# Moving the small operations of an inverse root from GpSimd to VectorE, and exchanging the stride of two PSUM evictions

**Profile.** One profiled execution on the slowest core, in us unless ns is written; L12 is line 12 of the kernel. 1 busy time (PEld: TensorE's weight loads), 2 busy tenths in 40 slices (PEclk: granted clock), 3 DMA queues, 4 the chain that ended last, 5 costly groups with the idle time before them and its releaser, 6 DMA issues. The chain is left out here.

```text
span 851.6 us, 27093 instructions
## 1 busy us (share of the span) xinstructions
PE 725.5 (85%) x8836; PEld 587.2 (69%) x8837; DVE 506.7 (60%) x1795; ACT 527.9 (62%) x1016; POOL 365.5 (43%) x446
## 2 busy tenths in 40 slices
PE   8988999732999999999787999986099999999970
PEld 4556667621888888888545687775068888888860
DVE  5778879750555555555374666755345555555545
ACT  4899989501666666666259898752066666666630
POOL 4265886774233333333441035577713333333330
PEclk8799999955999999999989999987589999999995
DMA  7133211121111111111250001111211111111118
GB/s 214 38 86 106 87 50 48 62 71 60 38 49 47 47 47 47 47 47 47 97 195 28 4 11 36 36 45 46 75 36 50 44 50 44 50 44 50 44 35 296
DMA packets 56923, 54.46 MB, mean 64 GB/s; under 512 B 8496, under 2 KB 47408, under 8 KB 56848
## 3 DMA queue, kind: packets, MB, share of 16 engines
q1 hardware_dynamic: 43504, 30.91, 12.9%
q0 software_dynamic: 8640, 18.11, 6.5%
q10 hardware_dynamic: 4704, 4.39, 1.6%
HBM read 29.51 MB, written 23.86 MB: 63 GB/s over the span
## 5 line engine op out<-in xcount | busy, mean ns | idle before, releaser
L1747 POOL DMA_INDIRECT expert_out<-moe_b_out,moe_b_place x71 | 68.1, 959 | 145.4 <-DVE moe_b_out L1903 145.4
L1747 POOL DMA_INDIRECT expert_out<-moe_a_out,moe_a_place x71 | 68.0, 957 | 145.6 <-DVE moe_a_out L1903 145.6
L1779 PE MATMUL wide<-wgu,moe_a_hi 128*128 x284 | 95.4, 417 | 0.0
L1779 PE MATMUL wide<-wgu,moe_b_hi 128*128 x284 | 95.2, 416 | 0.0
L1152 POOL DMA_INDIRECT routed<-stream,lb_place x64 | 62.4, 975 | 44.2 <-issue 15.7
L1795 PE MATMUL wide<-wd,moe_b_hidT 128*128 x568 | 75.3, 276 | 1.3 <-DVE moe_b_out L1903 0.7
L1795 PE MATMUL wide<-wd,moe_a_hidT 128*128 x568 | 75.3, 276 | 1.3 <-DVE moe_a_out L1903 0.7
L403 POOL DMA_INDIRECT routed<-stream,la_place x64 | 62.8, 982 | 23.8 <-issue 16.9
L1795 PEld LDWEIGHTS wide<-wd,moe_b_hidT 128*128 128x128 f32 x568 | 69.0, 192 | 2.0 <-issue 2.0
L1795 PEld LDWEIGHTS wide<-wd,moe_a_hidT 128*128 128x128 f32 x568 | 69.0, 192 | 1.9 <-issue 1.9
L1854 ACT ACTIVATE moe_b_glow<-wide 128x512 f32<-128x512 f32 x71 | 42.6, 600 | 44.7 <-PE wide L1779 44.6
(11 more groups left out here) (285 smaller groups left out, 1781.3 us busy)
## 6 DMA issues: line engine op xcount, KB each, us to landing
moe_a_rows<-routed SPq DMA_DIRECT2D x71, 67.0 KB, 1.8
moe_b_rows<-routed SPq DMA_DIRECT2D x71, 67.0 KB, 1.8
lb_outs<-expert_out SPq DMA_DIRECT2D x8, 512.0 KB, 3.9
stream<-in_x SPq DMA_DIRECT2D x8, 256.0 KB, 6.1
la_stage<-in_wg SPq DMA_DIRECT2D x8, 256.0 KB, 2.7
la_stage<-in_wu SPq DMA_DIRECT2D x8, 256.0 KB, 4.1
wd<-in_wd SPq DMA_DIRECT2D x8, 256.0 KB, 4.6
kept<-stream SPq DMA_DIRECT2D x8, 256.0 KB, 2.5
```

Of the source, the lines that this page charges most:

```text
L1747: pool.indirect_dma_start(d.expert[:, :], bass.IndirectOffsetOnAxis(ap=place[s % 4][:, 0:1], axis=0), out[u][:, :], None).then_inc(stored[ ...
L1779: last = nc.tensor.matmul(ps[u][:, :], x[u][:, :], w(j, part), start=i == 0, stop=i == 2)
```

**Timings so far.**

| what | value |
|---|---|
| median of 3 runs | 846.04 us (845.44 to 848.43) |
| profiled execution: its time, its span | 853.76 us, 851.6 us |
| mean granted TensorE clock | 0.906 |
| busy PE, DVE, ACT, POOL | 725.5, 506.7, 527.9, 365.5 us |
| busy DVE in 40 slices, tenths | 5778879750555555555374666755345555545 (printed with its leading slices) |
| second layer's attention, about | 420 to 575 us of the span |

**Computes.**

```python
x = L0_attn_a_x                                        # (16, 256, 128)
x = x + attn_a(_layernorm(x), ...)                     # 16 heads of 8, blocks of 64 positions
x = x + ffn(_layernorm(x), Wr, Wg, Wu, Wd)             # top 2 of 8 experts, hidden 512
x = x + attn_b(_layernorm(x), ...)                     # 16 heads over the 16 rows, plus a ring bias, then out_w
x = x + ffn(_layernorm(x), Wr, Wg, Wu, Wd)

def _layernorm(x, axis=-1, eps=1e-05):
    m = jnp.mean(x, axis=axis, keepdims=True)
    v = jnp.var(x, axis=axis, keepdims=True)
    return (x - m) / jnp.sqrt(v + eps)
```

**Change tried.** GpSimd keeps only the power. VectorE adds epsilon after its aggregation (behind a new semaphore) and, once the power is there, forms the product with the mean: in a new `centre` for the first norm, at the head of `scale_gap` for the second. In the second layer the second root moves ahead of a quad's second dispatched tile, `set_ones` comes one iteration later, and the two exchanging evictions read PSUM with the stride and write SBUF in a row. The first-layer hunks not shown equal those of the second.

```diff
             def root1(c):
                 u = c % 2
                 pool.wait_ge(moments, c + 1)
-                nc.gpsimd.tensor_scalar(root_in[u][:, 0, :], mom[u][:, :, 1], EPS, None, ALU.add)
-                nc.gpsimd.tensor_scalar(root_in[u][:, 1, :], mom[u][:, :, 0], -1.0, None, ALU.mult).then_inc(part_rooted, 1)
-                pool.wait_ge(part_rooted, 2 * c + 1)
                 if c >= 2:
                     pool.wait_ge(normed, c - 1)
-                nc.gpsimd.tensor_tensor(rstd[u][:, :], root_in[u][:, 0, :], k.const[:, C_ROOT:C_TOKEN].to_broadcast([P, BATCH]),
-                                        ALU.pow).then_inc(part_rooted, 1)
-                pool.wait_ge(part_rooted, 2 * c + 2)
-                nc.gpsimd.tensor_tensor(nmr[u][:, :], root_in[u][:, 1, :], rstd[u][:, :], ALU.mult).then_inc(rooted, 1)
+                nc.gpsimd.tensor_tensor(rstd[u][:, :], root_in[u][:, :], k.const[:, C_ROOT:C_TOKEN].to_broadcast([P, BATCH]),
+                                        ALU.pow).then_inc(rooted, 1)
...
             def root2(c):
                 u = c % 2
                 pool.wait_ge(moments2, c + 1)
-                rows = k.stream[:, c * BATCH:(c + 1) * BATCH, :]
-                nc.gpsimd.tensor_scalar(root_in2[u][:, 0, :], mom2[u][:, :, 1], EPS, None, ALU.add)
-                nc.gpsimd.tensor_scalar(root_in2[u][:, 1, :], mom2[u][:, :, 0], -1.0, None, ALU.mult).then_inc(part_rooted2, 1)
-                pool.wait_ge(part_rooted2, 2 * c + 1)
-                nc.gpsimd.tensor_tensor(rows[:, :, D + 4], root_in2[u][:, 0, :], k.const[:, C_ROOT:C_TOKEN].to_broadcast([P, BATCH]),
-                                        ALU.pow).then_inc(part_rooted2, 1)
-                pool.wait_ge(part_rooted2, 2 * c + 2)
-                nc.gpsimd.tensor_tensor(rows[:, :, D + 5], root_in2[u][:, 1, :], rows[:, :, D + 4], ALU.mult).then_inc(rooted2, 1)
+                nc.gpsimd.tensor_tensor(k.stream[:, c * BATCH:(c + 1) * BATCH, D + 4], root_in2[u][:, :],
+                                        k.const[:, C_ROOT:C_TOKEN].to_broadcast([P, BATCH]), ALU.pow).then_inc(rooted2, 1)
...
@@ second_layer, GpSimd's loop
                     dispatch(c * BATCH)
-                    dispatch(c * BATCH + 1)
                     if c + 1 < QUADS:
                         root2(c + 1)
+                    dispatch(c * BATCH + 1)
                     dispatch(c * BATCH + 2)
...
@@ measure1 and measure2, both layers
                 for t in range(BATCH):
                     last = nc.vector.bn_aggr(mom[u][:, t, :], stats[u][:, t, :])
-                last.then_inc(moments, 1)
+                last.then_inc(aggregated, 1)
+                dve.wait_ge(aggregated, c + 1)
+                nc.vector.tensor_scalar(root_in[u][:, :], mom[u][:, :, 1], EPS, None, ALU.add).then_inc(moments, 1)
...
+            def centre(c):
+                u = c % 2
+                dve.wait_ge(rooted, c + 1)
+                nc.vector.scalar_tensor_tensor(nmr[u][:, :], mom[u][:, :, 0], -1.0, rstd[u][:, :], ALU.mult, ALU.mult)\
+                    .then_inc(centred, 1)
+
             def scale_gap(c):
                 u = c % 2
                 dve.wait_ge(rooted2, c + 1)
+                rows = k.stream[:, c * BATCH:(c + 1) * BATCH, :]
+                nc.vector.scalar_tensor_tensor(rows[:, :, D + 5], mom2[u][:, :, 0], -1.0, rows[:, :, D + 4], ALU.mult, ALU.mult)
...
@@ first_layer, VectorE: centre(0) before the folded weights' wait, centre(1) before the folded bias, and in the loop
+                if 2 <= s + 3 < QUADS:
+                    centre(s + 3)
                 if 0 <= s + 1 < QUADS:
                     peak(2 * (s + 1), 0)
...
@@ second_layer, VectorE's loop
-                if c == -4:
+                if c == -3:
                     set_ones()
...
                 if 0 <= c - 3 < QUADS:
                     take(c - 3)
+                if 0 <= c + 4 < QUADS:
+                    centre(c + 4)
                 if 0 <= c + 5 < QUADS:
                     join(c + 5)
...
@@ second_layer, ScalarE
             def normalise1(c):
                 u = c % 2
-                act.wait_ge(rooted, c + 1)
+                act.wait_ge(centred, c + 1)
...
             def out_xT(c):
-                nc.scalar.activation(xT[c % 2][:, :].rearrange("p (t b s) -> p t s b", b=8, s=ROWS),
-                                     psP[0].rearrange("p (t s b) -> p t s b", b=8, s=ROWS), ACT.Copy).then_inc(copied, 1)
+                nc.scalar.activation(xT[c % 2][:, :].rearrange("p (t b s) -> p t b s", b=8, s=ROWS),
+                                     psP[0].rearrange("p (t s b) -> p t b s", b=8, s=ROWS), ACT.Copy).then_inc(copied, 1)
...
             def out_back(c):
-                nc.scalar.activation(mixT[:, :].rearrange("p (t s b) -> p t b s", b=8, s=ROWS),
-                                     psP[0].rearrange("p (t b s) -> p t b s", b=8, s=ROWS), ACT.Copy).then_inc(back_copied, 1)
+                nc.scalar.activation(mixT[:, :].rearrange("p (t s b) -> p t s b", b=8, s=ROWS),
+                                     psP[0].rearrange("p (t b s) -> p t s b", b=8, s=ROWS), ACT.Copy).then_inc(back_copied, 1)
```

More of the change, by code:

```diff
@@ L228, in first_layer @@
     BLK = 64
-    (stat, moments, rooted, part_rooted, normed, turned, copied, q_ready, q_out, k_ready, k_out, v_ready, v_out) = counted(
-        k, tag, "stat", "moments", "rooted", "part_rooted", "normed", "turned", "copied", "q_ready", "q_out", "k_ready",
+    (stat, moments, rooted, aggregated, centred, normed, turned, copied, q_ready, q_out, k_ready, k_out, v_ready, v_out) = counted(
+        k, tag, "stat", "moments", "rooted", "aggregated", "centred", "normed", "turned", "copied", "q_ready", "q_out", "k_ready",
         "k_out", "v_ready", "v_out")
@@ L234, in first_layer @@
         "inverted", "divided", "based", "summed")
-    (stat2, moments2, rooted2, part_rooted2, normed2, turned2, copied2, logits, taken, topped, indexed, hot_there, picked,
+    (stat2, moments2, rooted2, aggregated2, normed2, turned2, copied2, logits, taken, topped, indexed, hot_there, picked,
      seen_there, ranked, spotted, placed) = counted(
-        k, tag, "stat2", "moments2", "rooted2", "part_rooted2", "normed2", "turned2", "copied2", "logits", "taken", "topped",
+        k, tag, "stat2", "moments2", "rooted2", "aggregated2", "normed2", "turned2", "copied2", "logits", "taken", "topped",
         "indexed", "hot", "picked", "seen", "ranked", "spotted", "placed")
@@ L256, in first_layer @@
         stats, mom, root_in, rstd, nmr = (two(x, s) for x, s in (
-            ("stats", [P, BATCH, 6]), ("mom", [P, BATCH, 2]), ("root_in", [P, 2, BATCH]), ("rstd", [P, BATCH]), ("nmr", [P, BATCH])))
+            ("stats", [P, BATCH, 6]), ("mom", [P, BATCH, 2]), ("root_in", [P, BATCH]), ("rstd", [P, BATCH]), ("nmr", [P, BATCH])))
         stats2, mom2, root_in2 = (two(x, s) for x, s in (
-            ("stats2", [P, BATCH, 6]), ("mom2", [P, BATCH, 2]), ("root_in2", [P, 2, BATCH])))
+            ("stats2", [P, BATCH, 6]), ("mom2", [P, BATCH, 2]), ("root_in2", [P, BATCH])))
         norm = sb("norm", [P, BATCH, D])
@@ L689, in measure2 @@
                     last = nc.vector.bn_aggr(mom2[u][:, t, :], stats2[u][:, t, :])
-                last.then_inc(moments2, 1)
+                last.then_inc(aggregated2, 1)
+                dve.wait_ge(aggregated2, c + 1)
+                nc.vector.tensor_scalar(root_in2[u][:, :], mom2[u][:, :, 1], EPS, None, ALU.add).then_inc(moments2, 1)
             def peak(p, gp):
@@ L811, in _ @@
             last.then_inc(cleared, 1)
+            centre(0)
             dve.wait_ge(fold_loaded, 16 * FOLD_LOADS)
@@ L826, in _ @@
             nc.vector.tensor_copy(spare[:, :, D], k.const[:, C_TAIL + EXPERTS:C_HEAD]).then_inc(emptied_rows, 1)
+            centre(1)
             dve.wait_ge(folded, 1)
```

**Effect.** The changed kernel takes 836.71 us in the median of 10 runs (833.37 to 838.45), the kernel before 848.88 us in the median of 10 (843.50 to 854.02). The forecast of 844.0 us, 2.0 us faster, started from the 846.04 us of the first three runs.

What follows compares the result with a forecast made beforehand. TensorE was taken to bound both attention layers, so only layer starts and ends pay: 1.0 + 0.5 + 0.8, less about 0.3, is 2.0 us faster, giving 844.0 us, range 840.5 to 847.5.

Steps and rivals of the forecast that it cites:

- ScalarE, VectorE and GpSimd all have slack: Middle of the second layer: TensorE bounds, the other three engines have slack, so shorter steps there save no time.
- The 0.8 us counted for the roots' earlier start: Start of both layers: the first quad starts earlier as GpSimd loses three of four small operations per root, 0.4 us each.
- The start and the end of each layer, where one quad's chain runs alone: Both attention layers: the only places where shorter steps were said to turn into time.
- The 0.5 us counted for the last eviction: End of the layer: the last exchanged eviction, now shorter, gives back 0.5 us.
- reading PSUM with a stride costs no more than reading it in a row: Exchanged evictions on ScalarE: condition for getting back 0.50 and 0.43 us per quad.
- the 7 us they give back to ScalarE: Exchanged evictions over all quads: about 7 us of ScalarE time, in the middle vanishing behind TensorE.
- 1.5 us had been counted: Exchanged evictions, expected as the larger gain: about 1.0 us at the start and 0.5 us at the layer's end.
- The new waits of VectorE: VectorE, in order, waits for the power; at the second layer's start a join slips over 2 us, counted as nothing.
- The 0.3 us taken off for VectorE's extra work in the first layer: First layer: VectorE's added adds and products cost about 0.3 us, subtracted from the gain.
- The other side: First layer: VectorE passes 0.9 us per quad to the scores over 8 quads, about 851 us; slower by over 0.5%: 0.10.

**Why the prediction was wrong.**

**The main cause.** In the last quads of each attention stage GpSimd is the bound. It sends eight indirect DMAs per quad, one every 1.26 us, and the experts start 2.5 to 2.8 us after the last one has ended, in the traces of all eight kernels of this case: before the change TensorE stood idle for 19.93 us at the end of the first layer and for 15.75 us at the end of the second. Three of the four operations of each second inverse root stood between those DMAs. Taking them away shortened a quad from 12.10 to 11.13 us in the second layer, and the unbroken stretch of the first layer from 53.35 to 49.39 us: 3.96 us there and 3.86 us in the second layer, 7.8 us of the measured 12.2. With only this part made the kernel took 840.9 us, 8.0 us less than before by the medians. With two more powers of about 1.0 us behind each late second root the changed kernel went from 836.7 to 850.2 us, though no engine waits for their result.

**The step that failed** was the claim that ScalarE, VectorE and GpSimd all have slack and that a root's shorter steps pay only at the start of a layer, 0.4 us in each. It rests on the middle of the second layer, where GpSimd indeed waited up to 12.29 us for TensorE; its busy share of 43% of the span points the same way. In the last quads of the same trace only "issue" gaps of 0.30 us, in which it waits for nothing, stand between GpSimd's DMAs. The 0.8 us counted for the roots' earlier start stood in place of the 7.8 us that the stretches show. "The start and the end of each layer, where one quad's chain runs alone" was right as a place and wrong in its reason at the end: no quad's chain runs alone there, a queue empties. The 0.5 us counted for the last eviction fails by the same step: TensorE did wait 3.10 us for the last quad's eviction, until 589.81 us, but GpSimd was at its DMAs and roots without a wait until 615.64 us.

**The evictions.** That reading PSUM with a stride costs no more than reading it in a row was right: 1098 and 1030 ns became 594 and 597. That nearly all of the 7 us they give back to ScalarE vanishes behind TensorE was about right. Put back into the changed kernel they cost 1.0 us by the medians (837.7 against 836.7), and alone they gained 3.6 us (844.6 us, interval 0.8 to 7.0 us); 1.5 us had been counted, and they had been forecast as the larger part of the gain, which they are not. The Trainium skill ("SBUF — State Buffer", section "Door 1: The DMA port swizzle") says that SBUF is accessed in lines of 16 bytes and that each access which crosses to a new line pays a penalty. The trace agrees: the old writes stepped by 16 and 8 words of 4 bytes and took 1030 and 1098 ns, 1.7 and 1.8 times as long as a write in a row. Why the smaller step cost more, no run shows. The same place says that strided PSUM access slows matmuls; ScalarE's strided reads here, at 594 to 597 ns, show nothing of it.

**The new waits of VectorE.** It was forecast that VectorE, which works in order, now waits for the power and that this costs nothing. That held. Between 421 and 600 us it waited 6.3 us in all for the first root's power, and with the first root back on GpSimd the kernel took 835.2 us, the same as with it moved. Nor did the 0.4 us per layer for the earlier start show: the first root's part is neither a gain nor a loss that can be measured. The 0.3 us taken off for VectorE's extra work in the first layer is below what these runs resolve.

**The other side.** VectorE is busy 15.2 us longer (506.7 to 521.9 us). The slowdown to 851 us that this might have brought in the first layer did not come. (VectorE's row of 40 slices before reads 5778879750555555555374666755345555555545 in full; the table ahead of the prediction prints 37 digits of it, of which the first ten, the first layer's, are right.)

**What stays open.** The stretches account for 7.8 us of 12.2. The other 4.4 us is settled in part only. The evictions have a share of 1 us or somewhat more. The new place of the second root ahead of a quad's second tile was not run apart. With these two goes a wait of GpSimd for TensorE in the second layer's last quads: 2.38 us before the change and 1.59 us with only the second root moved, and none in the six traces that have the new evictions or the new place, one trace of each kernel.

TensorE's granted clock has a part as well: the kernel before ran between 842.1 and 855.8 us with a mean clock of 0.905 to 0.923, the changed one between 833.4 and 838.5 us with 0.912 to 0.929. Where the clocks are equal, at 0.921 to 0.923, six executions of before took 842.1 to 846.6 us, 844.1 us in the mean, and four of the changed kernel 834.4 to 836.0 us, 835.4 us in the mean. That is 8.7 us apart, so about 3.5 of the 12.2 us go with the lower clock of many executions of before. An exact share it is not, since shorter idle ends raise the mean clock themselves: the clock granted there before was 0.64 and 0.71. Nor does the 8.7 us confirm the 7.8 us of the stretches. At nearly the same clock the kernel with only the second root moved took 844.7 us (0.921) and 840.7 us (0.924), and three executions of the changed kernel with that root put back took 839.0 to 841.0 us (0.923), which leaves the second root 0 to 6 us at equal clock.

In the profiled execution of before the clock fell from 2.4 to 1.2 GHz for part of the stretch from 525.0 us, where TensorE was busy for 5.79 of 7.50 us, and again after 555 us; the changed kernel held 2.4 GHz from 480 to 570 us. Windows of the kernel before (start:end, length, busy time and instructions of PE, PEld, DVE, ACT and POOL, granted clock, DMA share, GB/s):

```profile
517.50:525.00 7.50, 7.43 (x272) 5.95 (x259) 5.29 (x16) 6.87 (x14) 3.82 (x4) 1.00 0.11 32
525.00:532.50 7.50, 5.79 (x151) 5.00 (x150) 2.94 (x19) 4.97 (x9) 3.68 (x6) 0.77 0.12 31
...
555.00:562.50 7.50, 5.52 (x182) 5.05 (x182) 2.96 (x15) 4.49 (x7) 4.08 (x6) 0.76 0.13 41
```

And of the changed kernel:

```profile
525.00:532.50 7.50, 7.50 (x274) 6.16 (x273) 5.02 (x17) 6.29 (x10) 3.12 (x4) 1.00 0.09 30
...
555.00:562.50 7.50, 6.75 (x166) 6.00 (x166) 4.88 (x35) 3.37 (x7) 6.06 (x7) 1.00 0.15 48
```

Whether the change causes fewer such falls, or only happens to show fewer, no run tells. With GpSimd's four operations of the second root put back, the changed kernel took 840.8 us in the median, 4.1 us more and not the 7.9 us by which the stretches grew in its own trace; that gap is open too. So the second root's part is worth 4.1 us by this run and 8.0 us by the run with it alone. Shown are the 7.8 us in the stretches and the direction, since all five executions with the root put back, 838.96 to 849.18 us, lie above the changed kernel's 833.37 to 838.45 us.

**What to carry to other kernels.**

A share of busy time over the span, or a look at the steady middle, says nothing of the last items of a pipeline. Follow each engine to the end of its stage and look for the one whose idle times are all "issue" and on whose last item the next stage waits: there each operation costs its full time plus the gap behind it, even one whose result nobody waits for. To test it, add a useless operation to that queue: here twelve of them, 12.5 us by estimate, cost 13.5 us, which is clearer than what putting single parts back showed.

**What the runs showed of the hardware.**

An indirect DMA of 128 rows of 536 bytes holds GpSimd for 0.96 us, and the next follows 0.30 us later, so the 64 of a layer would fill 81 us back to back. The Trainium skill ("DMA: Bandwidth & Descriptors", section "SWDGE vs HWDGE vs iDMA") says that for DMAs from GpSimd, direct and indirect, a Q7 core computes the descriptors in software, which fits a cost on the engine itself; the figures of 0.96 and 0.30 us are this trace's. A power of 128x4 numbers takes GpSimd 1.04 us, a sum or product of the same size 0.20 to 0.24 us in the last quads. At the second layer's start, in the kernel before, such a sum or product took up to 0.68 us; why, no run shows. VectorE takes 0.15 to 0.17 us for one. The three on GpSimd cost 0.97 us per quad in the second layer with the gaps around them, more than their busy time of 0.24 + 0.23 + 0.20 = 0.67 us, and 3.96 / 3 = 1.32 us each time in the first layer.
